# Two sixteen-group expert loops: one run of normalising steps for the last three groups, with sixteen zero products on TensorE between them

## The chip, the cores and the metric

The kernel runs on one core of a Trainium2 chip. The metric is device time in microseconds (us) of one execution. Several executions were timed without the profiler, and one more was taken with the hardware profiler; every row in this document comes from that one.

## The reference, cut to what matters

The model is a short stack over x of shape 2 x 1024 x 128: a gated feed-forward part, attention, the same feed-forward part again, a mixture of 16 experts, a linear (delta-rule) attention, and the same mixture of experts again. The change touches only the mixture, which is run twice:

```python
logits = x_flat @ Wr + br
topk_w, topk_idx = jax.lax.top_k(softmax(logits), 2)
h = x_flat @ W1[e] + b1[e]
h = _layernorm(h, g1, be1)         # over 128 hidden features
h = gelu(h)
expert_out = h @ W2[e] + b2[e]
y_flat = sum over the two chosen experts of topk_w * expert_out
```

Only the rows that chose an expert are computed for it.

## The kernel before, in words

**Rows into tiles.** The 2048 rows of x are two halves of 1024. In each half every row is sent twice (once for each of its two experts) into a buffer in which each expert's rows begin at a multiple of 128. That makes at most 31 tiles of 128 rows a half, each of one expert. GpSimd (POOL) sends the rows with indirect DMAs (line 1171) and, when the experts are done with a half, fetches them back with sixteen indirect DMAs (`moe_pool_fetch`, line 1186, the DMA at 1198), which VectorE adds to x (`moe_vector_add`, lines 1445 and 1450).

**Groups.** Four tiles are a group, the last of a half has three, so a half has 8 groups and the two halves, run as one loop, 16. This text counts them from 0 to 15 within a loop; group 15 has three tiles. The loop is there twice: the first expert loop ends at 429 us of the profiled execution, the second at 664 us. In the code `last` is one behind the last group in the functions of TensorE and ScalarE (`last - 3` is group 13) and the last group itself in that of VectorE.

**The steps of a group**, by the code's names:

- `turn_in` (PE, line 1243): the rows are transposed into PSUM; ScalarE copies them out (`rows`, 1341).
- `hidden` (PE, 1260): products with the first expert weights into one of four PSUM banks, 2 to 5, the bank by the group number modulo 4.
- `summed` (DVE, 1395): `bn_stats` of each tile in that bank. Then `rstds` (DVE, 1402 to 1412, and `rsqrt`, 235 to 245): one over the root of the variance, in sixteen instructions on a few numbers for each row, each waiting for the one before. Then `scaled` (DVE, 1419): the bank times that number, into SBUF.
- `turn` (PE, 1268): the scaled tiles are transposed back; it waits for `scaled`.
- `gelu` (ACT, 1351): four activations with the expert's scale and bias.
- `out` (PE, 1283 and 1285): the bias by one product of 512 columns, then products with the second expert weights.
- `out_in` (ACT, 1360): the copy out of PSUM, then `store`, a DMA that ScalarE issues (1222).

**Order on the engines.** Each engine runs the order written out for it. TensorE: for groups 0 to 12 `turn`, `turn_in` of the group four later, `hidden` of the group three later, `out`. So `hidden` of group 15 stands between `turn` and `out` of group 12. Behind the loop stand `turn` 13, `turn` 14, `out` 13, `turn` 15, `out` 14, `out` 15. ScalarE's tail: `gelu` 13, store 12, `gelu` 14, `out_in` 13, `gelu` 15, store 13, `out_in` 14, store 14, `out_in` 15, store 15. VectorE takes groups in sets, and each set has one run of the sixteen steps: group 0 alone (interleaved with the routing of the second half), then the pairs 1 and 2, 3 and 4, to 13 and 14, and at last group 15 alone: nine runs a loop. Within a set all `summed` come first, then the run, then all `scaled`.

**What follows a loop.** POOL waits for the stores of the second half and fetches its rows. Behind the first loop two of those sixteen fetches stand ahead of POOL's power step for the next norm (line 254), for which VectorE waits (line 285); then the linear attention begins. Behind the second loop the fetches, the additions and the stores of the result end the kernel.

**Zero products.** `keep_clock` (line 204) issues products of 128 x 128 zeros with 128 x 512 zeros into a bank that nothing reads. The kernel has 148 of them, none inside the tails of the loops.

The tail of TensorE's order, before:

```python
for u in range(u0, last - LEAD):      # LEAD = 3
    turn(u)
    if u + LEAD + 1 < last:
        turn_in(u + LEAD + 1)
    hidden(u + LEAD)
    ...
    out(u)
turn(last - 3)
turn(last - 2)
out(last - 3)
turn(last - 1)
out(last - 2)
out(last - 1)
```

Of the kernel before, what the change touches and what calls it, by code (L numbers as in the profile page):

```python
# [17 lines left out]
ALU = mybir.AluOpType  # L18
AX = mybir.AxisListType

P = 128
# [36 lines left out]
def build(nc, A):  # L58
    with ExitStack() as ctx:
# [36 lines left out]
        ps = ctx.enter_context(nc.psum_tensor("ps", [P, 8, 512], F32))  # L96
# [20 lines left out]
        def arena_f(at, *shape):  # L117
            n = 1
            for d in shape:
                n *= d  # L120
            v = arena[:, at:at + n]
            names = "abcd"[:len(shape)]
            if len(shape) == 1:
                return v
            return v.rearrange("p (" + " ".join(names) + ") -> p " + " ".join(names),
                               **{k: d for k, d in zip(names, shape)})
# [77 lines left out]
        def keep_clock(pe, bank, n):  # L204

            for _ in range(n):
                pe.matmul(ps[:, bank, :], zerob[:, 0:P], zerob[:, :], start=True, stop=True)  # L207

        def bc(ap, shape):
            return ap.to_broadcast(shape)  # L210
# [788 lines left out]
        t_xt = arena_f(14336, 2, 512)  # L999
        t_z = arena_f(15360, 4, 4, P)  # L1000
        t_a = arena_f(17408, 2, 512)
        t_ss = arena_f(18432, 2, 8, 6)
        t_rs = arena_f(19472, 2, 8)

        TURN_IN_BANKS = (0, 1)
        HIDDEN_BANKS = (2, 3, 4, 5)
# [32 lines left out]
        def tiles_in(g):  # L1039
            return min(4, NTL - 4 * (g % NGR))  # L1040
# [191 lines left out]
        def moe_tensor(pe, pair, between):  # L1232
            u0 = NGR * pair[0].i
            last = u0 + 2 * NGR
            where = {}

            def turn_in(u):
                m, g = pair[(u - u0) // NGR], (u - u0) % NGR
                pe.wait_ge(t.xg[g], 16 * (m.i + 1))
                if u >= u0 + 2:  # L1240
                    pe.wait_ge(t.xtc, u - 1)
                for j in range(tiles_in(g)):
                    ins = pe.transpose(ps[:, TURN_IN_BANKS[u % 2], j * P:(j + 1) * P], t_xg[:, m.b, g, j, :], cc("ident"))  # L1243
                ins.then_inc(t.xt, 1)

            def hidden(u):
                m, g = pair[(u - u0) // NGR], (u - u0) % NGR
                k = tiles_in(g)
                if g == 0:
                    pe.wait_ge(m.tab, m.i + 1)  # L1250
                regs = [pe.alloc_register(f"e{u}_{j}") for j in range(4)]
                pe.load(regs, r_tab[m.b][0:1, 4 * g:4 * g + 4])
                at = [pe.snap(r, min_val=0, max_val=(NE - 1) * P) for r in regs]
                where[u] = regs, at
                pe.wait_ge(t.xtc, u + 1)
                if u >= u0 + 4:
                    pe.wait_ge(t.z, u - 3)
                bank = HIDDEN_BANKS[u % 4]
                for j in range(k):
                    ins = pe.matmul(ps[:, bank, j * P:(j + 1) * P], t_xt[:, u % 2, j * P:(j + 1) * P],  # L1260
                                    w1[:, :, :].rearrange("c e f -> c (e f)")[:, bass.ds(at[j], P)], start=True, stop=True)
                ins.then_inc(t.h, 1)

            def turn(u):
                g = (u - u0) % NGR
                pe.wait_ge(t.z, u + 1)
                for j in range(tiles_in(g)):
                    ins = pe.transpose(ps[:, turn_bank(last - u), j * P:(j + 1) * P], t_z[:, u % 4, j, :], cc("ident"))  # L1268
                ins.then_inc(t.zt, 1)

            def out(u):
                m, g = pair[(u - u0) // NGR], (u - u0) % NGR
                k = tiles_in(g)
                pe.wait_ge(t.ac, u + 1)
                bank = out_bank(last - u)
                if u == last - 1:
                    pe.wait_ge(t.yc, u - 1)
                elif u >= u0 + 1 and u != last - 2:
                    pe.wait_ge(t.yc, u)
                regs, at = where.pop(u)  # L1280
                if g == 0:
                    pe.wait_ge(m.brow, 48 * m.turn)
                pe.matmul(ps[:, bank, :], pick[:, g, :], brow[:, m.b, :, :], start=True, stop=False)  # L1283
                for j in range(k):
                    ins = pe.matmul(ps[:, bank, j * P:(j + 1) * P], t_a[:, u % 2, j * P:(j + 1) * P],  # L1285
                                    w2[:, :, :].rearrange("c e f -> c (e f)")[:, bass.ds(at[j], P)], start=False, stop=(j == k - 1))
                ins.then_inc(t.y, 1)
                for r in regs:
                    pe.free_register(r)

            def counts_read(m):
                pe.wait_ge(m.pick, m.i + 1)
                pe.wait_ge(m.gsel, m.i + 1)

            pe.wait_ge(pair[0].slot, pair[0].i + 1)
            counts_read(pair[0])
            pe.wait_ge(s_w1, 1)
            turn_in(u0)
            keep_clock(pe, HIDDEN_BANKS[3], 2)
            hidden(u0)  # L1300
            turn_in(u0 + 1)
            between(0)
            turn_in(u0 + 2)
            hidden(u0 + 1)
            turn_in(u0 + 3)
            hidden(u0 + 2)
            between(1)
            keep_clock(pe, HIDDEN_BANKS[3], 6)
            pe.wait_ge(pair[1].slot, pair[1].i + 1)
            for u in range(u0, last - LEAD):  # L1310
# [4 lines that stand above are left out]
                if u == u0:  # L1315
                    counts_read(pair[1])
                out(u)
            turn(last - 3)
            turn(last - 2)
            out(last - 3)  # L1320
            turn(last - 1)
            out(last - 2)
            out(last - 1)

        def turn_bank(left):
# [62 lines left out]
        def moe_vector_tiles(dve, vs, pair, slots, behind):  # L1388
            u0 = NGR * pair[0].i

            def summed(u):
                dve.wait_ge(t.h, u + 1)
                at, pos = place(u)
                for j in range(tiles_in(u)):
                    ins = nc.vector.bn_stats(t_ss[:, at, pos + j, :], ps[:, HIDDEN_BANKS[u % 4], j * P:(j + 1) * P])  # L1395
                ins.then_inc(t.ss, 1)

            def place(u):

                return (u + 1) // 2 % 2, 4 * ((u + 1) % 2)  # L1400

            def rstds(first, last):

                at, pos = place(first)
                k = 4 * (last - first) + tiles_in(last)
                st = t_ss[:, at, pos:pos + k, :]
                v, d = small[:, 19, 0:k], small[:, 15, 0:k]
                nc.vector.scalar_tensor_tensor(out=v, in0=st[:, :, 2], scalar=P * EPS, in1=st[:, :, 5], op0=ALU.add, op1=ALU.add)
                yield vs.mark(nc.vector.tensor_tensor(d, st[:, :, 1], st[:, :, 4], ALU.subtract))
                yield vs.mark(nc.vector.scalar_tensor_tensor(out=d, in0=d, scalar=0.25, in1=d, op0=ALU.mult, op1=ALU.mult))  # L1410
                yield vs.mark(nc.vector.scalar_tensor_tensor(out=v, in0=v, scalar=1.0 / P, in1=d, op0=ALU.mult, op1=ALU.add))
                yield from rsqrt(vs, t_rs[:, at, pos:pos + k], v, k, at=16, ti=1)

            def scaled(u):
                k = tiles_in(u)
                at, pos = place(u)
                if u >= u0 + 4:
                    dve.wait_ge(t.zt, u - 3)
                nc.vector.tensor_tensor(
                    t_z[:, u % 4, 0:k, :], ps[:, HIDDEN_BANKS[u % 4], 0:P * k].rearrange("p (j f) -> p j f", f=P),  # L1420
                    bc(t_rs[:, at, pos:pos + k].unsqueeze(2), [P, k, P]), ALU.mult).then_inc(t.z, 1)

            last = u0 + 2 * NGR - 1
            for u in range(u0 - 1, last + 1, 2):
                groups = range(max(u, u0), min(u + 1, last) + 1)
                for v in groups:
                    summed(v)
                dve.wait_ge(t.ss, groups[-1] + 1)
                if u < u0:
                    vs.finish_both(slots, Chain(rstds(groups[0], groups[-1])))  # L1430
                else:
                    vs.finish(Chain(rstds(groups[0], groups[-1])))
                for v in groups:
                    scaled(v)
            behind()
# [1067 lines left out]
```

## Time and profile before

| what | value |
|---|---|
| runs without the profiler | 692.04, 692.24, 696.5 us; median 692.24 |
| profiled execution, its own time | 697.18 us |
| span in it, first to last instruction | 695.4 us |
| PE busy | 515.7 us, 74% of the span |
| DVE busy | 461.3 us, 66% |
| ACT busy | 314.3 us, 45% |
| POOL busy | 163.7 us, 24% |
| mean granted clock of TensorE | 0.865 |

Shares of the chain that ended last: PE 42%, DVE 21%, issue 11%, another core or an unknown queue 10%, ACT 7%, POOL 4%, DMA 3%.

How to read it: a share of busy time is a mean over stages with different limits, so it does not say what a change in one stage is worth. For that one reads, in the stage itself, which wait ends last. The granted clock is a share of TensorE's full 2.4 GHz; a stretch has 1.00 or 0.50 (1.2 GHz), and a window over both something between. In a timeline a row is a start, a duration from the first start to the last end of that many merged instructions, the engine and line, and in brackets the idle time ahead of it with its releaser.

### The profile page before, as it was taken

To read this page: it belongs to the slowest core of one execution; us is meant where nothing else is said; L and a number is where in the kernel's file an instruction comes from. 1 tells how busy PE (TensorE), PEld (TensorE's weight loads), DVE (VectorE), ACT (ScalarE), POOL (GpSimd) and SP (SyncE) were. 2 spreads that over 40 slices of the span, in tenths; PEclk is the share of its full clock that TensorE was granted. 3 is DMA by queue.
4 is the path that set the end of the run, shared out by engine and by line. 5 is a ranking of instruction groups with operands and counts; after the bars stand their busy time and mean duration, and the time that the engine had idled before them with its cause. 6 is when DMAs were issued, how large, how long until landed. Compare 5 with 4: busy or idle time off the path is not lost.

```text
span 695.4 us, 9369 instructions
## 1 busy us (share of the span) xinstructions
PE 515.7 (74%) x3072; PEld 281.6 (41%) x3072; DVE 461.3 (66%) x1226; ACT 314.3 (45%) x613; POOL 163.7 (24%) x206
## 2 busy tenths in 40 slices
PE   7779899999999989956629748769868481795520
PEld 3532322222222224434427636636534351674410
DVE  5987989888888755666537717676776373473522
ACT  2555467677767778431136526612420020673410
POOL 5010200000011000172630341710005256007135
PEclk9889999999999999995959958878988696797675
DMA  5028000593400200045137322100000051523232
GB/s 183 1 54 167 3 0 20 129 229 117 124 3 5 57 2 1 0 162 140 39 111 229 81 69 75 46 13 1 0 1 33 21 144 60 143 82 80 58 91 72
DMA packets 55773, 49.48 MB, mean 71 GB/s; under 512 B 5406, under 2 KB 47918, under 8 KB 55342
## 3 DMA queue, kind: packets, MB, share of 16 engines
q1 hardware_dynamic: 34974, 31.21, 16.8%
q0 software_dynamic: 4368, 9.54, 5.2%
q10 hardware_dynamic: 16384, 8.13, 4.3%
q8 instruction: 26, 0.43, 0.3%
q14 instruction: 21, 0.17, 0.1%
HBM read 25.90 MB, written 20.60 MB: 67 GB/s over the span
## 4 chain that ended last, share of the span: by engine, by line
PE 42%; DVE 21%; issue 11%; another core or an unknown queue 10%; ACT 7%; POOL 4%; DMA 3%; SPq 1%; POOLq 0%; ACTq 0%; DVEq 0%
PE ps L819 7%; DVE arena L867 7%; PE ps L809 6%; PE ps L766 6%; PE ps L1285 5%; ACT arena L1351 4%; POOL arena L1198 2%; PE ps L1283 2%; PE ps L1260 2%; PE ps L1631 1%; PE ps L1268 1%; DVE arena L1889 1%; POOL small L254 1%; PE ps L207 1%
## 5 line engine op out<-in xcount | busy, mean ns | idle before, releaser
L867 DVE TENSOR_REDUCE arena<-ps 128x1 f32<-128x1024 f32 x128 | 150.9, 1218 | 26.2 <-PE ps L766 25.8
L932 ACT ACTIVATE arena<-ps 128x512 f32<-128x512 f32 x256 | 138.6, 602 | 55.3 <-PE ps L809 52.9
L1198 POOL DMA_INDIRECT arena<-rows_out,route x64 | 61.5, 962 | 138.2 <-DMA rows_out<-arena 95.6
L809 PE MATMUL ps<-arena 99*128 99x512 bf16 x256 | 85.6, 383 | 1.4 <-ACT arena L932 1.0
L766 PE MATMUL ps<-arena 96*128 96x512 bf16 x256 | 77.0, 382 | 7.0 <-DVE arena L867 6.7
L1171 POOL DMA_INDIRECT rows_in<-xl,route x64 | 62.1, 970 | 62.5 <-DVE route L1123 44.3
L1395 DVE BATCH_NORM_STATS2 arena<-ps 128x6 f32<-128x128 f32 x124 | 27.4, 284 | 70.6 <-remote 47.0
L819 PE MATMUL ps<-arena 128*32 128x512 f32 x512 | 68.2, 605 | 1.9 <-ACT arena L928 1.3
L1283 PE MATMUL ps<-brow,pick 24*128 24x512 bf16 x32 | 13.6, 424 | 64.6 <-ACT arena L1351 58.5
L809 PEld LDWEIGHTS ps<-arena 99*128 99x128 bf16 x256 | 22.3, 97 | 73.2 <-ACT arena L932 48.6
L1351 ACT ACTIVATE arena<-ps,route 128x128 f32<-128x128 f32 x124 | 46.4, 461 | 9.5 <-remote 6.0
L254 POOL TENSOR_TENSOR small<-small,nhalf 128x8 f32<-128x8 f32 x11 | 18.2, 1656 | 134.6 <-DVE small L276 134.5
L207 PE MATMUL ps<-zerob 128*128 128x512 bf16 x148 | 42.4, 438 | 1.4 <-POOL zerob L2089 1.4
L1285 PE MATMUL ps<-w,arena 128*128 x248 | 41.7, 318 | 0.0
L1360 ACT ACTIVATE arena<-ps 128x512 f32<-128x512 f32 (+1 forms) x32 | 18.7, 584 | 50.8 <-PE ps L1285 30.6
L1260 PE MATMUL ps<-w,arena 128*128 x248 | 37.5, 297 | 4.9 <-ACT arena L1341 3.3
L766 PEld LDWEIGHTS ps<-arena 96*128 96x128 bf16 x256 | 22.0, 98 | 40.9 <-DVE arena L867 18.7
L1285 PEld LDWEIGHTS ps<-w,arena 128*128 128x128 f32 x248 | 35.0, 217 | 8.5 <-issue 8.5
L947 POOL CAST arena<-arena 128x16 bf16<-128x16 f32 x7 | 2.2, 320 | 150.0 <-issue 96.0
L1260 PEld LDWEIGHTS ps<-w,arena 128*128 128x128 f32 x248 | 33.6, 209 | 7.6 <-issue 7.2
L1341 ACT ACTIVATE arena<-ps,cst 128x512 f32<-128x512 f32 (+1 forms) x32 | 21.8, 684 | 28.6 <-PE ps L1243 13.6
L1283 PEld LDWEIGHTS ps<-brow,pick 24*128 24x128 bf16 x32 | 3.0, 92 | 71.2 <-issue 40.3
(280 smaller groups left out, 848.0 us busy)
## 6 DMA issues: line engine op xcount, KB each, us to landing
arena<-rows_in SPq DMA_DIRECT2D x28, 256.0 KB, 3.4
rows_out<-arena ACTq DMA_DIRECT2D x28, 256.0 KB, 2.6
rows_in<-zerob SPq DMA_DIRECT2D x2, 1920.0 KB, 10.9
arena<-att_parts SPq DMA_DIRECT2D x12, 256.0 KB, 8.7
arena<-in_consts SPq DMA_DIRECT2D x2, 1024.0 KB
arena<-zerob SPq DMA_DIRECT2D x1, 2048.0 KB, 9.0
arena<-att_parts SPq DMA_DIRECT2D x14, 128.0 KB, 8.2
att_parts<-arena SPq DMA_DIRECT2D x6, 256.0 KB
```

The lines of the kernel that those rows point to most:

```text
L207: pe.matmul(ps[:, bank, :], zerob[:, 0:P], zerob[:, :], start=True, stop=True)
L766: ins = pe.matmul(ps[:, bank + keys, :], a_qs[0:96, b, h, j * P:(j + 1) * P], a_ks[0:96, b, h, keys * 512:(keys + 1) * 512], start=True, s ...
L809: pe.matmul(ps[:, score_bank(n), :], a_ks[0:99, b, h0 + h4, i * P:(i + 1) * P], a_qs[0:99, b, h0 + h4, half * 512:(half + 1) * 512], start ...
L819: ins = pe.matmul(ps[32 * h4:32 * h4 + 32, VALUE_BANK, :], a_v[:, TB * b + i, h0 + h4, :], a_p[:, (4 * step + h4) % 16, :], start=(i == 0) ...
L867: nc.vector.tensor_reduce(a_nm[:, o % 2, k:k + 1], ps[:, bank:bank + 2, :].rearrange("p a b -> p (a b)"), AX.X, ALU.max, negate=True).then ...
L932: nc.scalar.activation(a_p[:, n % 16, :], ps[:, score_bank(n), :], ACT.Exp, scale=0.25).then_inc(a.ex, 1)
L1171: pool.indirect_dma_start(out=rows_in[b], out_offset=bass.IndirectOffsetOnAxis(ap=r_slot[b][:, k * TB + j:k * TB + j + 1], axis=0), in_=xl ...
L1198: pool.indirect_dma_start(out=t_yg[:, b, k, j, :], out_offset=None, in_=rows_out[b], in_offset=bass.IndirectOffsetOnAxis(ap=r_slot[b][:, k ...
L1260: ins = pe.matmul(ps[:, bank, j * P:(j + 1) * P], t_xt[:, u % 2, j * P:(j + 1) * P], w1[:, :, :].rearrange("c e f -> c (e f)")[:, bass.ds( ...
L1283: pe.matmul(ps[:, bank, :], pick[:, g, :], brow[:, m.b, :, :], start=True, stop=False)
L1285: ins = pe.matmul(ps[:, bank, j * P:(j + 1) * P], t_a[:, u % 2, j * P:(j + 1) * P], w2[:, :, :].rearrange("c e f -> c (e f)")[:, bass.ds(a ...
L1351: ins = nc.scalar.activation(t_a[:, u % 2, j * P:(j + 1) * P], ps[:, turn_bank(last - u), j * P:(j + 1) * P], ACT.Gelu, bias=r_sel[m.b][:, ...
```

## The change

VectorE's sets become group 0 alone, the pairs 1 and 2 to 11 and 12, and one set of groups 13, 14 and 15, so that a loop has eight runs of the sixteen steps, the last one over 11 tiles. The statistics and the results of a run get flat buffers of 16 places, in which the last set takes places 0 to 10. TensorE gets zero products, into the bank that was group 12's: ten behind `out` 12, four behind `turn` 14, two behind `out` 14. Both loops get this.

```diff
-        t_ss = arena_f(18432, 2, 8, 6)
-        t_rs = arena_f(19472, 2, 8)
+        t_ss = arena_f(18432, 16, 6)
+        t_rs = arena_f(19472, 16)
...
+            idle = HIDDEN_BANKS[(last - 4) % 4]
...
                 out(u)
+            keep_clock(pe, idle, 10)
             turn(last - 3)
             turn(last - 2)
+            keep_clock(pe, idle, 4)
             out(last - 3)
             turn(last - 1)
             out(last - 2)
+            keep_clock(pe, idle, 2)
             out(last - 1)
...
             def place(u):
 
-                return (u + 1) // 2 % 2, 4 * ((u + 1) % 2)
+                return 8 if u == last else 4 * ((u - u0 + 3) % 4) if u < last - 2 else 4 * (u - last + 2)
...
             last = u0 + 2 * NGR - 1
-            for u in range(u0 - 1, last + 1, 2):
-                groups = range(max(u, u0), min(u + 1, last) + 1)
+            together = [(u0,)] + [(u, u + 1) for u in range(u0 + 1, last - 2, 2)] + [(last - 2, last - 1, last)]
+            for groups in together:
                 for v in groups:
                     summed(v)
                 dve.wait_ge(t.ss, groups[-1] + 1)
-                if u < u0:
+                if groups[0] == u0:
                     vs.finish_both(slots, Chain(rstds(groups[0], groups[-1])))
                 else:
                     vs.finish(Chain(rstds(groups[0], groups[-1])))
```

The rest of the diff rewrites the indices of `summed`, `rstds` and `scaled` for the flat buffers.

## Rows read from the trace of the kernel before

**Rows 1.** Costliest groups: busy, mean ns, idle before and its main releaser
```profile
L1395 DVE BATCH_NORM_STATS2 arena<-ps 128x6 f32<-128x128 f32 x124 | 27.4, 284 | 70.6 <-remote 47.0
...
L1283 PE MATMUL ps<-brow,pick 24*128 24x512 bf16 x32 | 13.6, 424 | 64.6 <-ACT arena L1351 58.5
```

**Rows 2.** Chain that ended last, tail of the second loop: start, us, what
```profile
656.62 1.10 PE ps L1285 x8
...
658.24 0.45 ACT arena L1351
...
660.17 1.09 PE ps L1285 x8
...
661.91 1.09 PE ps L1285 x8
...
663.38 0.88 PE ps L1285 x6
...
664.80 3.01 DMA rows_out<-arena
```

**Rows 3.** Timeline of DVE, tail of the second loop and behind it
```profile
649.03 1.68 DVE L1395 BATCH_NORM_STATS2 arena<-ps 128x6 f32<-128x128 f32 x8 [15.28 <-remote]
650.74 0.17 DVE L1408 SCALAR_TENSOR_TENSOR small<-arena 128x8 f32<-128x8 f32 x1
...
653.85 1.29 DVE L1419 TENSOR_TENSOR arena<-ps,arena 128x512 f32<-128x512 f32 x2
655.53 0.69 DVE L1395 BATCH_NORM_STATS2 arena<-ps 128x6 f32<-128x128 f32 x3 [0.39 <-PE ps L1260]
656.26 0.16 DVE L1408 SCALAR_TENSOR_TENSOR small<-arena 128x3 f32<-128x3 f32 x1
...
659.30 0.56 DVE L1419 TENSOR_TENSOR arena<-ps,arena 128x384 f32<-128x384 f32 x1
...
676.91 0.61 DVE L1445 SCALAR_TENSOR_TENSOR x<-arena,route,x 128x128 f32<-128x128 f32 x2 [12.36 <-DMA arena<-rows_out,route]
```

**Rows 4.** Timeline of PE, tail of the second loop
```profile
654.43 1.07 PE L1260 MATMUL ps<-w,arena 128*128 x6
...
656.55 1.16 PE L1285 MATMUL ps<-w,arena 128*128 x8
657.54 1.04 PE L1268 MATMUL ps<-cst,arena 128*128 128x128 f32 x8
...
661.10 0.49 PE L1268 MATMUL ps<-cst,arena 128*128 128x128 f32 x3
```

**Rows 5.** Timeline of PE, zero products of line 207, ahead of the first loop
```profile
290.19 5.34 PE L207 MATMUL ps<-zerob 128*128 128x512 bf16 x24
...
324.98 4.45 PE L207 MATMUL ps<-zerob 128*128 128x512 bf16 x10
```

**Rows 6.** Windows: stretch, length, busy time by engine, granted clock, DMA share, GB/s
```profile
290.20:295.50 5.30, 5.30 (x26) 2.24 (x23) 4.92 (x25) 0.00 (x0) 0.86 (x1) 1.00 0.00 0
325.00:329.40 4.40, 4.40 (x13) 1.48 (x13) 4.02 (x16) 0.43 (x2) 0.00 (x0) 0.50 0.98 252
421.00:430.00 9.00, 7.14 (x48) 5.46 (x49) 8.31 (x37) 6.13 (x16) 0.00 (x0) 1.00 0.32 88
656.00:665.00 9.00, 6.80 (x45) 5.12 (x45) 7.86 (x35) 6.29 (x16) 0.00 (x0) 1.00 0.43 121
```

**Rows 7.** Timelines of DVE, PE and ACT, tail of the first loop and behind it
```profile
413.86 1.68 DVE L1395 BATCH_NORM_STATS2 arena<-ps 128x6 f32<-128x128 f32 x8 [15.00 <-remote]
...
420.20 0.69 DVE L1395 BATCH_NORM_STATS2 arena<-ps 128x6 f32<-128x128 f32 x3 [0.22 <-PE ps L1260]
...
422.38 1.04 PE L1268 MATMUL ps<-cst,arena 128*128 128x128 f32 x8
...
423.07 0.45 ACT L1351 ACTIVATE arena<-ps,route 128x128 f32<-128x128 f32 x1
...
436.48 0.17 DVE L285 SCALAR_TENSOR_TENSOR small<-small 128x8 f32<-128x8 f32 x1 [4.73 <-POOL small L254]
```

More of the change, by code:

```diff
@@ L1392, in summed, with rstds @@
                 dve.wait_ge(t.h, u + 1)
-                at, pos = place(u)
+                pos = place(u)
                 for j in range(tiles_in(u)):
-                    ins = nc.vector.bn_stats(t_ss[:, at, pos + j, :], ps[:, HIDDEN_BANKS[u % 4], j * P:(j + 1) * P])
+                    ins = nc.vector.bn_stats(t_ss[:, pos + j, :], ps[:, HIDDEN_BANKS[u % 4], j * P:(j + 1) * P])
                 ins.then_inc(t.ss, 1)
             def place(u):
-                return (u + 1) // 2 % 2, 4 * ((u + 1) % 2)
[L1402 to L1406, printed above, removed]
+                return 8 if u == last else 4 * ((u - u0 + 3) % 4) if u < last - 2 else 4 * (u - last + 2)
+            def rstds(first, end):
+                pos = place(first)
+                k = 4 * (end - first) + tiles_in(end)
+                st = t_ss[:, pos:pos + k, :]
                 v, d = small[:, 19, 0:k], small[:, 15, 0:k]
@@ L1411, in rstds @@
                 yield vs.mark(nc.vector.scalar_tensor_tensor(out=v, in0=v, scalar=1.0 / P, in1=d, op0=ALU.mult, op1=ALU.add))
-                yield from rsqrt(vs, t_rs[:, at, pos:pos + k], v, k, at=16, ti=1)
+                yield from rsqrt(vs, t_rs[:, pos:pos + k], v, k, at=16, ti=1)
             def scaled(u):
                 k = tiles_in(u)
-                at, pos = place(u)
+                pos = place(u)
                 if u >= u0 + 4:
@@ L1420, in scaled @@
                     t_z[:, u % 4, 0:k, :], ps[:, HIDDEN_BANKS[u % 4], 0:P * k].rearrange("p (j f) -> p j f", f=P),
-                    bc(t_rs[:, at, pos:pos + k].unsqueeze(2), [P, k, P]), ALU.mult).then_inc(t.z, 1)
+                    bc(t_rs[:, pos:pos + k].unsqueeze(2), [P, k, P]), ALU.mult).then_inc(t.z, 1)
             last = u0 + 2 * NGR - 1
-            for u in range(u0 - 1, last + 1, 2):
-                groups = range(max(u, u0), min(u + 1, last) + 1)
+            together = [(u0,)] + [(u, u + 1) for u in range(u0 + 1, last - 2, 2)] + [(last - 2, last - 1, last)]
+            for groups in together:
                 for v in groups:
```

## The prediction

> **What bounds the kernel now.** I read the shares of busy time first, and they settle nothing: no engine is full. Then the costliest groups of instructions, for the lines that the change touches. VectorE's statistics of the expert loops are 27.4 us of work with 70.6 us of idle time ahead of them, 47.0 of it put down to "remote", a releaser that the profile does not know [rows 1]; the bias product that opens each `out` has 64.6 us of idle time ahead of it, mostly behind ScalarE's gelu (L1351) [rows 1]. So the loops wait more than they work, and what one edit is worth has to be read from the tail itself. There I read the chain that ended last in order of time, and then the timelines of VectorE and TensorE.
>
> The reader is to see two things. First, from 656 us on the chain holds ScalarE and TensorE alone: `out` 12 ends at 656.62 + 1.10 = 657.72, `gelu` 13 starts at 658.24, and the products of `out` 13, 14 and 15 begin at 660.17, 661.91 and 663.38, the last store at 664.80 [rows 2]. VectorE is not in it. Second, VectorE is almost never idle in that stretch: a long wait of 15.28 us ends at 649.03, then come statistics of groups 13 and 14 (1.68 us), their run from 650.74, two `scaled` from 653.85, statistics of group 15 from 655.53 after only 0.39 us of waiting, its run from 656.26, its `scaled` at 659.30 [rows 3]. That engine works through a second run while TensorE and ScalarE finish groups 12 and 13. The first loop's tail has the same shape: a wait of 15.00 us that ends at 413.86, statistics of 15 at 420.20, `turn` 13 at 422.38, `gelu` 13 at 423.07 [rows 7].
>
> **The change part by part.** All terms are made against the profiled execution, 697.18 us with a span of 695.4, so 1.8 us lie around the span; the runs' median is 692.24, 4.94 us less. I work out a difference from rows and add it to either.
>
> *The run removed.* Sixteen steps. The run over 3 tiles takes 659.30 - 656.26 = 3.04 us, that over 8 takes 653.85 - 650.74 = 3.11 [rows 3]. Five more tiles cost 0.07, so three more than 8 cost some 0.04; I take 3.11 for 11 tiles and keep 3.0 to 3.5 as bounds. VectorE saves one run, 3.04 us a loop. But the shared run cannot start before the statistics of group 15, and these wait for `hidden` 15, which ends at 654.43 + 1.07 = 655.50 [rows 4]. That time does not move: `hidden` 15 stands behind `out` 11 and `turn` 12, which the change leaves alone. So the statistics of 14 end at 649.03 + 1.68 = 650.71 and VectorE then sits idle for 4.8 us, where before it made the pair's run. What is queued behind that wait is everything it still owes to groups 13, 14 and 15.
>
> *Group 13 becomes late (second loop).* Statistics of 15 end at 655.53 + 0.69 = 656.22, the run goes from 656.26 to 659.37, `scaled` 13 takes half of 1.29 (two take that [rows 3]) to 660.02, `scaled` 14 to 660.66, `scaled` 15 (0.56) to 661.2, against 659.86 before. `turn` 13 was free to go at 657.54 [rows 4]; now it waits until about 660.05. Four transposes take 0.60 us: eight take 1.04 and three 0.49 [rows 4], so each more is 0.11. `gelu` 13 can start at 660.66 instead of 658.24 [rows 2]: 2.42 us later. From there on the chain is the old one: `out` 13 behind `gelu` 13, and so on in the same distances, since `scaled` 14 and 15 are there before their turns (15's turn came at 661.10 [rows 4] and comes 2.4 later, at 663.5, behind 661.2).
>
> *First loop.* 420.20 + 0.69 + 0.04 + 3.11 + 0.65 + 0.02 + 0.60 = 425.31 for `gelu` 13, against 423.07 [rows 7]: 2.24 us later.
>
> *The zero products.* 24 of them took 5.34 us at a granted clock of 1.00, 10 took 4.45 at 0.50 [rows 5, 6]: 0.22 and 0.445 us each. Both tails are granted 1.00 now [rows 6], so I take 0.22. The ten start where `turn` 13 started and end 2.2 us later: 657.54 + 2.2 = 659.7, in front of 660.05, and 422.38 + 2.2 = 424.6, in front of 424.7. They lie in the new wait, with 0.1 to 0.3 us to spare. The four take 0.9 us behind `turn` 14, to about 662.0; `out` 13 waits for `gelu` 13, which from 658.24 to `out` 13's products at 660.17 took 1.93 with the bias product in it, so it comes not before 662.2. Hidden, with 0.2 to spare. The two have no such cover: `out` 14 ends at 661.91 + 1.09 = 663.00 and `out` 15 followed at once (its products at 663.38 behind a bias product of 0.38) [rows 2]. They cost 0.44 a loop. If the cover is gone (the low clock) see the rivals.
>
> *Costed at nothing.* The flat buffers change addresses alone. VectorE's later end (by 1.3 us) is hidden: behind the first loop it waits 4.73 us for POOL's step, which stands behind fetches that wait for the last store [rows 7], and behind the second 12.36 us for the fetched rows [rows 3]. Both of these waits move with the last store, so the delay of a loop is passed on whole.
>
> *A rule against the row.* VectorE's rows show that a step costs the same over 3 and over 8 tiles (3.04 and 3.11 us a run [rows 3]). The Trainium skill, "VectorE: DVE Perf Modes", section "Rules for kernel authors", tells authors of chained operations to make the number of operations small, which is what the change does, and the trace agrees on the price of a step. By that rule alone two runs fewer would be a gain of 6.1 us; the rows put the removed run beside TensorE's chain, and the sum goes by them.
>
> *Sum.* Second loop 2.42 + 0.44 = 2.86, first loop 2.24 + 0.44 = 2.68, together 5.5 us. Profiled: 697.18 + 5.5 = 702.7. Against the median: 692.24 + 5.5 = **697.8 us**, 0.8% slower.
>
> **The rivals.**
>
> 1. *The low clock makes the zero products stick out.* Place: the three stretches of zero products, if TensorE is at 1.2 GHz there. For it: a long wait lies just ahead of each tail [rows 3, 7], and where the clock was 0.50 ten took 4.45 us [rows 5, 6]. Against it: 1.00 in both tails [rows 6], and the products themselves add work. Price: the ten end at 657.54 + 4.45 = 662.0, 1.95 us behind `scaled` 13; the four take 1.78 instead of 0.9, behind transposes that are slower too, and come out some 1.2 us behind `gelu` 13; the two cost 0.89, 0.45 more. 3.6 us more a loop: 701.4 with one loop, 705.0 with both. The Trainium skill, "TensorE: Matmul & The Clock Gate", section "What happens when you issue a matmul", says that products keep program order and only weight loads are pulled ahead, so that `turn` 13 could not pass them; no row of before shows a transpose behind such products in these tails.
>
> 2. *Not slower: the removed run was on the path.* Place: `turn` 15. Were VectorE the last one there, its 3.04 us a loop would come off the end: 692.24 - 6.1 + 0.9 (the two products, twice) = 687.0. For it: VectorE's dense work in the tail. Against it: `scaled` 15 ends at 659.86 and its `turn` came at 661.10 [rows 3, 4], 1.2 us of slack, and group 13 is needed first. It decides only where `hidden` 15 is done before the statistics of 14 are, that is 4.8 us earlier than the rows have it.
>
> 3. *One loop's delay is swallowed.* The linear attention behind the first loop could hold a wait on something that doesn't move. Then only the second loop counts: 692.24 + 2.86 = 695.1. For it: a few hundred us of mixed waits follow. Against it: the first thing that follows waits for POOL's step behind the fetches [rows 7].
>
> 4. *The long wait moves.* The 15.00 and 15.28 us have no known releaser [rows 3, 7]. If they hang on the place of instructions in their streams (TensorE gets 32 more a loop with their weight loads, VectorE 16 fewer), a few us may come or go, either way: 692 or below, or 703. Against it: both loops have the same wait within 0.3 us, though they lie at different places of the streams.
>
> **How the numbers follow.** Forecast 0.60 (its own range 694.5 to 700.5, from the bounds of the run and a change of the clock somewhere in the stages behind), rival 1 0.13, rival 2 0.08, rival 3 0.12, rival 4 0.07. Of two measured medians of this kernel, about 1% apart is what can be told from no change; that is 6.9 us, or 685.3 and 699.2. Slower by more: a quarter of the forecast (0.15), rival 1 (0.13), a part of rival 4 (0.03), together 0.31. Faster by more: little of rivals 2 and 4, 0.05. Within 1%: 0.64. The range from 692.0 to 702.5 leaves out rival 2, the lower part of 4 and rival 1 in both loops, some 0.18.
>
> **What the changed profile would show.** If the steps are right: `bn_stats` of groups 13 and 14 followed by an idle time of some 4.5 us that ends with TensorE's L1260; one run of 16 steps over 11 tiles of about 3.1 us; `turn` 13 some 2.3 us behind `out` 12's end with the ten products between; `gelu` 13 with an idle time of 2 to 3 us ahead of it, released by L1268; the last store some 2.8 us later behind the end of `hidden` 15 than now (664.80 - 655.50 = 9.3, so 12.1). If instead ten products stand ahead of a `turn` 13 whose `scaled` is long done, rival 1 holds. The prediction is wrong if `hidden` 15 ends before the statistics of 14 do, or if the long wait is gone or doubled.

## The result, and the profile after

The changed kernel took 702.3 us (median of 10 runs, 697.96 to 707.24) against 693.47 for the kernel before on the same chip (10 runs): a ratio of 1.0125, 95% interval 1.0085 to 1.0165, which on 693.47 is 8.7 us with ends at 5.9 and 11.4. It is slower, as forecast; the forecast was 5.5 us more, a little below that interval. A second set of runs on another chip (run `e5_change_again`, below) gave 1.0076, interval 1.0046 to 1.0106, or 5.3 us on 700.98. Together the two intervals reach from 3.2 to 11.4 us. The profiled execution of the changed kernel took 705.37 us with a span of 703.6, 8.2 above that of before.

The measure that this section and the experiments use is the tail of a loop: from the start of the bias product (L1283) that opens `out` 11 to the issue of the last store, both read from the timelines. The columns between are the distances from one bias product to the next.

| kernel, loop | out 11 to 12 | 12 to 13 | 13 to 14 | 14 to 15 | 15 to last store | tail |
|---|---|---|---|---|---|---|
| before, first | 5.07 | 3.55 | 1.74 | 1.47 | 1.81 | 13.64 |
| before, second | 5.05 | 3.56 | 1.73 | 1.48 | 1.80 | 13.62 |
| changed, first | 5.06 | 8.03 | 1.73 | 1.83 | 1.81 | 18.46 |
| changed, second | 5.06 | 6.20 | 1.73 | 1.84 | 1.80 | 16.63 |

The tails are 4.82 and 3.01 us longer, together 7.83 of the 8.2 us. The other stretches moved by -0.65 (ahead of the first tail), +1.81 (between the tails) and -0.79 us (behind the second), together 0.4. In the changed kernel VectorE's statistics have 80.9 us of idle time ahead of them, 10.3 more than in [rows 1], and the part with an unknown releaser is 47.0 as before:

```profile
L1399 DVE BATCH_NORM_STATS2 arena<-ps 128x6 f32<-128x128 f32 x124 | 27.5, 285 | 80.9 <-remote 47.0
```

The chain of the second loop's tail, in order of time (start, us, what), answers to [rows 2]. VectorE is now in it: `scaled` 13, `turn` 13, `gelu` 13, and the two zero products (L207) ahead of `out` 15:

```profile
665.40 0.70 DVE arena L1423
...
666.15 0.68 PE ps L1268 x4
...
666.85 0.43 ACT arena L1355 x2
...
671.62 0.43 PE ps L207 x2
...
673.79 2.05 DMA rows_out<-arena
```

The timelines of VectorE, TensorE and ScalarE in the same tail answer to [rows 3, 4]:

```profile
655.74 0.89 DVE L1399 BATCH_NORM_STATS2 arena<-ps 128x6 f32<-128x128 f32 x4 [9.83 <-remote]
...
660.41 1.06 PE L1260 MATMUL ps<-w,arena 128*128 x6
...
661.51 0.69 DVE L1399 BATCH_NORM_STATS2 arena<-ps 128x6 f32<-128x128 f32 x3 [4.88 <-PE ps L1260]
662.24 0.18 DVE L1412 SCALAR_TENSOR_TENSOR small<-arena 128x11 f32<-128x11 f32 x1
...
663.53 2.32 PE L207 MATMUL ps<-zerob 128*128 128x512 bf16 x10
...
665.40 1.75 DVE L1423 TENSOR_TENSOR arena<-ps,arena 128x512 f32<-128x512 f32 x3
666.15 1.25 PE L1268 MATMUL ps<-cst,arena 128*128 128x128 f32 x8 [0.30 <-DVE arena L1423]
666.85 0.46 ACT L1355 ACTIVATE arena<-ps,route 128x128 f32<-128x128 f32 x1 [2.53 <-PE ps L1268]
667.24 1.03 PE L207 MATMUL ps<-zerob 128*128 128x512 bf16 x4
...
669.73 0.49 PE L1268 MATMUL ps<-cst,arena 128*128 128x128 f32 x3
```

The reader is to see the new wait of 4.88 us for `hidden` 15 (L1260), the run over 11 tiles of 665.40 - 662.24 = 3.16 us, the ten products, which are done 0.30 us before `turn` 13 may go, and `gelu` 13, for which ScalarE now waits 2.53 us behind that turn. In the first loop the same products end late. Timelines of its tail, the rows that answer to [rows 7], and under them the windows (granted clock in the third column from the end):

```profile
420.13 0.69 DVE L1399 BATCH_NORM_STATS2 arena<-ps 128x6 f32<-128x128 f32 x3 [5.25 <-PE ps L1260]
...
420.94 2.08 PE L1285 MATMUL ps<-w,arena 128*128 x8
422.81 3.59 PE L207 MATMUL ps<-zerob 128*128 128x512 bf16 x10
...
424.03 1.75 DVE L1423 TENSOR_TENSOR arena<-ps,arena 128x512 f32<-128x512 f32 x3
...
426.23 1.04 PE L1268 MATMUL ps<-cst,arena 128*128 128x128 f32 x8
```

```profile
421.00:426.00 5.00, 5.00 (x18) 2.95 (x18) 4.49 (x21) 0.60 (x1) 0.00 (x0) 0.56 0.00 0
426.00:434.00 8.00, 7.12 (x46) 4.81 (x44) 6.73 (x30) 5.64 (x14) 0.00 (x0) 1.00 0.32 93
656.00:660.90 4.90, 3.74 (x16) 3.31 (x17) 0.63 (x4) 2.42 (x7) 0.00 (x0) 0.50 0.19 54
661.00:674.00 13.00, 11.04 (x66) 6.79 (x64) 9.66 (x38) 7.40 (x19) 0.00 (x0) 1.00 0.42 117
```

`scaled` 13 is done near 424.7 (a third or so of 1.75 behind 424.03), and `turn` 13 goes at 426.23, when the ten products let it. `out` 12 took 2.08 us there; in [rows 4] it took 1.16. The clock was 0.50 up to there and came back in the midst of the products; in the second loop it was back by 661.

### The profile page after: what moved, and what is told of

It is laid out like the page before. It is cut to its first block, busy times and chain, and to the rows that moved or that the text cites. A ratio compares the mean times of both kernels' runs of the same rounds, so it can differ in the third digit from the quotient of the medians.

```text
span 703.6 us, 9399 instructions
## 1 busy us (share of the span) xinstructions
PE 519.8 (74%) x3104; PEld 281.4 (40%) x3104; DVE 456.6 (65%) x1194; ACT 314.6 (45%) x613; POOL 164.3 (23%) x206
## 4 chain that ended last, share of the span: by engine, by line
PE 45%; DVE 21%; another core or an unknown queue 11%; issue 8%; ACT 7%; POOL 4%; DMA 2%; SPq 0%; POOLq 0%; ACTq 0%; DVEq 0%
PE ps L819 8%; DVE arena L867 6%; PE ps L809 6%; PE ps L766 6%; PE ps L1285 5%; ACT arena L1355 4%; PE ps L207 2%; POOL arena L1198 2%; PE ps L1260 2%; PE ps L1283 2%; PE ps L1635 2%; PE ps L1268 1%; POOL small L254 1%; PE ps L1243 1%
## 5 line engine op out<-in xcount | busy, mean ns | idle before, releaser
L1399 DVE BATCH_NORM_STATS2 arena<-ps 128x6 f32<-128x128 f32 x124 | 27.5, 285 | 80.9 <-remote 47.0
L1283 PE MATMUL ps<-brow,pick 24*128 24x512 bf16 x32 | 13.8, 431 | 65.5 <-ACT arena L1355 59.0
L207 PE MATMUL ps<-zerob 128*128 128x512 bf16 x180 | 50.8, 430 | 1.4 <-POOL zerob L2093 1.4
L1260 PE MATMUL ps<-w,arena 128*128 x248 | 36.9, 295 | 3.8 <-ACT arena L1345 3.2
L1260 PEld LDWEIGHTS ps<-w,arena 128*128 128x128 f32 x248 | 33.2, 208 | 6.2 <-issue 5.9
L1283 PEld LDWEIGHTS ps<-brow,pick 24*128 24x128 bf16 x32 | 3.0, 92 | 72.5 <-issue 39.5
```

## The experiments

Each kernel was timed against the kernel before on the same chip, e8 with a single execution. The tails are those of the one profiled execution of each kernel, so a tail says nothing of how often its clock came out that way in the timed runs.

**e1: the shared run without the products.**

```diff
-            keep_clock(pe, idle, 10)
...
-            keep_clock(pe, idle, 4)
...
-            keep_clock(pe, idle, 2)
```

> The shared run of groups 13 to 15 stays, the sixteen zero products go. Measure: from the product that opens out 11 to the issue of the last store, 13.6 us in both loops before, 18.5 (first) and 16.6 (second) after the change. Theory (group 13's scaled waits for hidden 15, the products lie mostly inside that wait): both tails 16.0 us when the clock is back by out 12, gelu 13 idle some 2.4 us ahead released by L1268, total 4.7 us above the kernel before; if the clock stays at 0.50 through out 12 and 13 without the products, up to 3 us more in that loop. Rival (the products alone cost the time): tails 13.6, total as before.

Measured: 713.24 us against 696.89, ratio 1.022 (1.0165 to 1.0275); tails 19.77 and 20.44. Far above both expectations. `out` 12 to 13 is 6.25 and 6.92, and every distance behind it is at the low clock: 3.18, 2.54 and 2.74 in both loops. TensorE's timeline in the second loop, then the windows:

```profile
667.62 1.16 PE L1285 MATMUL ps<-w,arena 128*128 x8
671.52 1.97 PE L1268 MATMUL ps<-cst,arena 128*128 128x128 f32 x8 [2.73 <-DVE arena L1419]
...
674.76 2.08 PE L1285 MATMUL ps<-w,arena 128*128 x8
```

```profile
668.00:670.00 2.00, 0.78 (x7) 0.59 (x6) 1.66 (x11) 0.60 (x1) 0.00 (x0) 0.99 0.02 4
670.00:683.00 13.00, 9.87 (x36) 7.31 (x36) 6.94 (x23) 5.74 (x14) 0.00 (x0) 0.50 0.37 102
```

The clock had come back for `out` 12 (1.16 us). Then the new wait left TensorE idle for 2.73 us (2.52 in the first loop), the clock fell to 0.50 at 670, and it stayed there to the last store: `out` 13 took 2.08. The tails are 6.1 and 6.8 us longer than those of the kernel before, where the wait itself is some 2.4 a loop. Behind the first loop the clock was still 0.50 from 437 to 448. So the wait for group 13 costs twice, once itself and once through the clock; the products pay for the second.

**e2: the products without the shared run.** The sixteen products of the change are put into the kernel before; VectorE's sets stay as they were.

```diff
+            keep_clock(pe, idle, 10)
             turn(last - 3)
             turn(last - 2)
+            keep_clock(pe, idle, 4)
             out(last - 3)
             turn(last - 1)
             out(last - 2)
+            keep_clock(pe, idle, 2)
```

> The sets of VectorE as before, only the sixteen zero products put in. Theory: group 13 is ready when turn 13 comes, so nothing hides the ten products: 2.2 us at a granted 1.00 or 4.45 at 0.50, plus 0.44 or 0.89 for the two, so tails of 16.2 us, or 18.5 in a loop whose clock is still low; total 5 to 7 us above before. The two parts of the change then overlap: their sum (9.7 us or more) is more than the change costs. Rival (the products are free and only hold the clock): tails 13.6, total as before or up to 1.5 us below.

Measured: 698.62 us against 696.89, ratio 1.0037 (1.0003 to 1.0072); tails 16.11 and 16.10. TensorE's timeline in the second loop:

```profile
659.68 1.16 PE L1285 MATMUL ps<-w,arena 128*128 x8
660.67 2.32 PE L207 MATMUL ps<-zerob 128*128 128x512 bf16 x10
662.83 1.04 PE L1268 MATMUL ps<-cst,arena 128*128 128x128 f32 x8
```

`turn` 13 waits for nothing but the products and comes 2.16 us behind the place where they start: the tails are as the theory had them (16.2). The expected total, 5 to 7 us more, was missed: over the whole kernel the timed runs show 2.6 us (0.2 to 5.0), less than the 5.0 of the two profiled tails. Where the rest went is not shown.

**e3: the wait without the shared run.** As e1, but the last set makes two runs again, all behind the three statistics.

```diff
+                if groups[-1] == last:
+                    for run in ((last - 2, last - 1), (last,)):
+                        vs.finish(Chain(rstds(run[0], run[-1])))
+                        for v in run:
+                            scaled(v)
+                    continue
```

> No products; VectorE takes all statistics of groups 13, 14 and 15 first, but then makes two runs, over 8 and over 3 tiles, as many as before. Theory (the wait for hidden 15 costs, the number of runs hardly counts): gelu 13 is as late as with the shared run (2.4 us), turn 15 waits some 0.8 us more for its second run, tails 16.8 us, total 6.4 us above before. Rival (the wider shared run is what costs): tails near 13.6 to 14.4, total within 1.5 us of before. Against run e1 this prices the run that the change saves: 0.8 us a loop by the theory, 3.0 if it all lay on the path.

Measured: 708.58 us against 696.89, ratio 1.0167 (1.0116 to 1.0217); tails 19.67 and 20.39. Both expected lengths were missed, since the clock fell as in e1. Set beside e1 (19.77 and 20.44), with one run more a loop the tail is no longer. VectorE's second run, and `turn` 15 on TensorE:

```profile
668.76 0.15 DVE L1408 SCALAR_TENSOR_TENSOR small<-arena 128x3 f32<-128x3 f32 x1
...
671.78 0.56 DVE L1419 TENSOR_TENSOR arena<-ps,arena 128x384 f32<-128x384 f32 x1
...
673.42 0.85 PE L1268 MATMUL ps<-cst,arena 128*128 128x128 f32 x3
```

The second run takes 3.02 us (671.78 - 668.76), and `scaled` 15 ends at 672.34, 1.1 us before group 15's turn. So at this clock the run that the change saves is worth nothing, and what the shared run waits for is the cost. That is shown at a granted 0.50 alone, where TensorE and with it `turn` 15 are late. At 1.00 it would be a little: e3 needed 4.79 us from its first `scaled` (667.55) to the end of `scaled` 15; put behind the changed kernel's 665.40 that makes 670.19, against a `turn` 15 at 669.73 there. By this estimate, which no run tests, the shared run saves some 0.5 us a loop against two runs behind the same wait. Against the kernel before it saves nothing, as `scaled` 15 was there 1.24 us before its turn (659.86 and 661.10, [rows 3, 4]).

**e4: five products instead of sixteen.**

```diff
-            keep_clock(pe, idle, 10)
+            keep_clock(pe, idle, 5)
...
-            keep_clock(pe, idle, 4)
...
-            keep_clock(pe, idle, 2)
```

> As the changed kernel, but five zero products ahead of turn 13 instead of ten and none behind turn 14 and out 14. Theory: five take 1.1 us at 1.00 and 2.2 at 0.50, so they end inside the wait for group 13 (2.3 to 2.5 us) at either clock: tails 16.0 us in both loops, total 4.7 us above before and some 3 to 4 below the changed kernel if the ten were met by the low clock there in one loop. Rival (the ten are needed to bring the clock back): a tail of 17 us or more with 0.50 in out 13 and 14.

Measured: 702.76 us against 696.89 (medians 5.9 apart), ratio 1.0145 (1.009 to 1.02); tails 16.99 and 16.18. Its first loop had the low clock through `out` 12, as the changed kernel's first profile had:

```profile
424.18 2.34 PE L207 MATMUL ps<-zerob 128*128 128x512 bf16 x5
426.31 1.23 PE L1268 MATMUL ps<-cst,arena 128*128 128x128 f32 x8
```

Five at that clock end some 0.3 us behind `scaled` 13 (near 426.0), and the distance from `out` 12 to 13 is 6.93 us where ten made it 8.03. The clock held through `out` 13, 14 and 15 (distances 1.73 and 1.48), so the rival falls. So 1.1 us of the changed kernel's first tail were products that outlasted the wait, and the last two products bought nothing here. In the second loop, at 1.00, the distance is 6.12 with five products and was 6.20 with ten. The expected first tail (16.0) and total were missed: the ratio makes 10.1 us (6.3 to 13.9) where 4.7 was expected. Whether five are better than ten in the whole kernel is not resolved, since the interval holds the changed kernel's ratio.

**e5: the changed kernel again.**

> The changed kernel once more, for a second look at its tails and a second ratio. In the first look its tails (out 11 to last store) were 18.5 us in the first loop, where the granted clock was 0.50 through out 12 and most of the ten products, and 16.6 in the second, where it was 1.00 from out 12 on. Theory (where the clock comes back differs from execution to execution): each tail is either 16.6 or 18.5 us, not necessarily in the same loop as before, and the total is 6 to 9 us above before. Rival (the change itself keeps the clock low in the first loop): 18.5 and 16.6 again, the same loop.

Measured: 706.57 us against 700.98, ratio 1.0076 (1.0046 to 1.0106); tails 15.75 and 16.67. The total, 5.3 us more (3.2 to 7.4), is near the lower end of what was expected. From `out` 12 to 13 it is 5.96 and 6.23, so in this execution the ten products met a granted 1.00 in both loops; the first tail is shorter still because the clock rose during `out` 11 (4.41 to `out` 12 instead of 5.06). The rival falls: the change does not keep the clock low in the first loop.

**e6 and e7: the long wait filled, without and with the change.** Forty products a loop, twenty ahead of `out` 10 and twenty ahead of `out` 11, in both kernels.

```diff
+                if u in (last - 6, last - 5):
+                    keep_clock(pe, HIDDEN_BANKS[u % 4], 20)
                 out(u)
```

> The kernel before, with twenty zero products ahead of out 10 and twenty ahead of out 11 in each loop, inside the long wait where TensorE sits idle and its clock falls to 0.50. Theory: the clock is 1.00 at out 11, which takes 1.5 us instead of 2.6, and turn 12 is 0.45 us shorter, so tails of 12.1 us instead of 13.6; total 3 us below before, and 1 us more where out 10 gains too. Rival (the wait ahead of out 10 is too short for the products, or the clock does not hold): tails 13.6, total up to 5 us above before.

> The changed kernel with the same forty products a loop in the long wait. Theory (what the change costs beyond 2.9 us a loop is the low clock under the ten products): both tails 15.0 us, that is 2.9 above the same filling without the change, total 5.7 us above it and some 3 above before; the ten products take 2.2 us in both loops. Rival (the first loop's tail is longer for another reason): first tail 17 us or more at a granted 1.00.

Measured: tails 12.13 and 12.14 without the change, 14.90 and 14.89 with it. The bias products of `out` 12 and 13 in the first loop, in e6 and then in e7:

```profile
427.12 0.39 PE L1283 MATMUL ps<-brow,pick 24*128 24x512 bf16 x1 [0.98 <-ACT arena L1353]
...
430.68 0.38 PE L1283 MATMUL ps<-brow,pick 24*128 24x512 bf16 x1 [1.22 <-ACT arena L1353]
```

```profile
428.30 0.39 PE L1283 MATMUL ps<-brow,pick 24*128 24x512 bf16 x1 [0.98 <-ACT arena L1357]
...
434.26 0.39 PE L1283 MATMUL ps<-brow,pick 24*128 24x512 bf16 x1
```

At one and the same clock the change costs 2.77 and 2.75 us a loop: `out` 12 to 13 5.96 instead of 3.56, which is 2.40 for the late group 13, and `out` 14 to 15 1.84 instead of 1.48, which is 0.36 for the two products. Both kernels were slower in all, and that was not expected: 710.57 and 713.15 against 700.98, ratios 1.0133 (1.0085 to 1.018) and 1.0168 (1.012 to 1.0216). The two medians are 2.6 us apart where 5.7 was expected; with six runs each and more than 3 us of interval either way, that neither bears out nor contradicts the 5.5 us of the tails. TensorE's timeline in e6 shows why both were slower:

```profile
398.26 3.58 PE L207 MATMUL ps<-zerob 128*128 128x512 bf16 x15
403.39 0.59 PE L207 MATMUL ps<-zerob 128*128 128x512 bf16 x2 [1.55 <-issue]
405.52 0.58 PE L207 MATMUL ps<-zerob 128*128 128x512 bf16 x1 [1.54 <-issue]
406.93 0.59 PE L207 MATMUL ps<-zerob 128*128 128x512 bf16 x1 [0.83 <-issue]
409.73 0.58 PE L1283 MATMUL ps<-brow,pick 24*128 24x512 bf16 x1 [2.21 <-issue]
```

After some fifteen, products for which the profile shows no wait go out one or two at a time, up to 1.55 us apart, and push `out` 10 and everything behind it. POOL's fetches run there from 392.6 to 412.3.

**e8: POOL's fetches behind the loop.** The rows of the first half are fetched only after the last `out_in`.

```diff
+            pool.wait_ge(t.yc, 2 * NGR)
             moe_pool_fetch(pool, m3[0])
...
+            pool.wait_ge(t.yc, 4 * NGR)
             moe_pool_fetch(pool, m5[0])
```

> The kernel before, with POOL's sixteen fetches of the first half held back until the last out_in of the loop; everything is still computed. It asks what the wait of 15 us ahead of the statistics of group 13 is. Theory G (POOL's indirect DMAs keep TensorE's signals from VectorE and ScalarE): the wait is gone in both loops, groups 13 to 15 follow at 3.6 us each, the loops end some 15 us earlier, and the fetches come behind them, 20 us more each: total 5 to 15 us above before. Theory I (the place of the instructions in their streams): waits of 15 us stay where they were and the total is 35 to 40 us above before.

Measured, one execution: 714.63 us against 700.98. The 15 us in the loop are gone, and the groups follow one another without a break. Timelines of TensorE and VectorE, first loop and behind it:

```profile
399.68 0.39 PE L1283 MATMUL ps<-brow,pick 24*128 24x512 bf16 x1 [0.32 <-ACT arena L1351]
...
403.23 0.38 PE L1283 MATMUL ps<-brow,pick 24*128 24x512 bf16 x1 [0.40 <-ACT arena L1351]
...
406.79 0.39 PE L1283 MATMUL ps<-brow,pick 24*128 24x512 bf16 x1 [0.98 <-ACT arena L1351]
...
412.49 0.90 PE L1268 MATMUL ps<-cst,arena 128*128 128x128 f32 x3 [0.67 <-DVE arena L1419]
...
425.25 0.61 DVE L1445 SCALAR_TENSOR_TENSOR x<-arena,route,x 128x128 f32<-128x128 f32 x2 [12.81 <-DMA arena<-rows_out,route]
...
430.24 0.61 DVE L1445 SCALAR_TENSOR_TENSOR x<-arena,route,x 128x128 f32<-128x128 f32 x2 [3.73 <-DMA arena<-rows_out,route]
...
431.65 1.09 PE L1560 MATMUL ps<-cst,x 128*128 128x128 f32 x4 [13.61 <-issue]
```

`out` 10, 11 and 12 follow at 3.6 us. Theory I falls, and so much of theory G holds: without the fetches in the loop the long wait is gone. The first loop ends 11.0 us earlier (418.60 and 429.64), not 15: without the wait VectorE is late, so that `turn` 15 waits 0.67 us for it, and the clock falls in the same place in both loops, where `out` 13 takes 1.16 us and `out` 14 2.08. No idle time of TensorE from `out` 10 to the end of the loop is longer than 1.21 us there. The 13.61 us behind the loop are another kind of wait: these products transpose x, and line 1558 holds them until VectorE has added half of the fetched rows to it, which it does from 425.25 and from 430.24, as the fetches land. So e8 does not show whether the fetches hold up other engines at their new place.

**e9, e10 and e11: two edits to the kernel before.** e9 moves `turn` 13 ahead of `out` 12 and `gelu` 13 ahead of `out_in` 12; e10 puts eight products ahead of `out` 11; e11 does both.

```diff
+                if u == last - 5:
+                    keep_clock(pe, HIDDEN_BANKS[u % 4], 8)
+                if u == last - 4:                            # e9, e11
+                    pe.wait_ge(t.ac, u + 1)
+                    turn(last - 3)
                 out(u)
-            turn(last - 3)
...
+                if u == last - 4:                            # e9, e11, ScalarE
+                    gelu(last - 3)
                 out_in(u)
-            gelu(last - 3)
```

> The kernel before, with turn 13 moved ahead of out 12 on TensorE (behind a wait for gelu 12) and gelu 13 ahead of out_in 12 on ScalarE. Theory (the tail of the kernel before is the chain of ScalarE and TensorE, with group 13 ready early, which is what the change gives up): gelu 13 starts under out 12, some 1.4 us earlier, and of that 0.7 us a loop are left at the end, because out 13 then waits for out_in 12: tails 12.9 us instead of 13.6, total 1.4 us below before, less than a median here can tell. Rival (VectorE's last run bounds the tail): tails 13.6, with turn 15 waiting for L1419.

> The kernel before, with eight zero products ahead of out 11 alone, where TensorE waits 5.6 us. Theory A (an instruction of TensorE that falls into POOL's fetches is issued late, as the filled wait ahead of out 10 showed, while one behind them is not): two or three of the eight go out haltingly until the fetches have landed, the rest follow at 0.43 us, out 11 starts within 0.5 us of before; tails 12.1 to 13.7 us by where the clock comes back, total within 2 us of before. Theory B (any product in that wait pushes out 11 back): out 11 starts 3 us later against the end of the long wait, total 5 us above before.

> The kernel before with both edits of the last two runs: turn 13 ahead of out 12, and eight zero products ahead of out 11. Theory (they act at different places: the products on the clock at out 11, 1.5 us a loop, the early turn on the wait of gelu 13, 0.5 us a loop as measured): tails 11.5 to 11.7 us in both loops, against 12.1 to 12.3 with the products alone and 13.2 with the early turn alone at the high clock; total 1 to 5 us below before. Rival (with the clock up, VectorE's run for group 15 becomes the end): turn 15 waits for L1419 and the tails stay at 12.1.

Measured: e9 693.61 us against 695.82, ratio 0.9962 (0.9929 to 0.9995), tails 14.76 and 13.16; the first had a granted 0.50 through `out` 12. e10 695.78 against 695.82, ratio 1.0013 (0.9975 to 1.005), tails 12.13 and 12.28. e11 694.47 against 694.46, ratio 1.0 (0.9971 to 1.0028), tails 11.66 and 14.75; in the second the clock was not back in time. e10's products, first loop:

```profile
407.99 0.39 PE L207 MATMUL ps<-zerob 128*128 128x512 bf16 x1
410.11 0.58 PE L207 MATMUL ps<-zerob 128*128 128x512 bf16 x1 [1.73 <-issue]
412.21 2.72 PE L207 MATMUL ps<-zerob 128*128 128x512 bf16 x6 [1.52 <-issue]
415.11 0.39 PE L1283 MATMUL ps<-brow,pick 24*128 24x512 bf16 x1 [0.17 <-ACT arena L1353]
```

As theory A has it, two go out haltingly, six follow at once, and `out` 11 starts when `gelu` 11 lets it. e9's second tail is 0.46 us shorter than before, where 0.7 was expected, and its first is longer, at the low clock. e11's first tail is as expected, its second and its total are not. e9 alone lies below the kernel before by more than its interval, by 0.05 to 0.7%; since e11 holds the same edit and does not, I take no version as settled.

## Why the prediction was right, and where it was not

**The statistics of 15 do not move.** Right. `hidden` 15 ends at 661.47, 0.75 us before `out` 12 starts (before: 655.50, and 0.73 us), and VectorE idles 4.88 and 5.25 us for it (forecast 4.8).

**The run over 11 tiles.** It took 3.16 and 3.17 us (424.03 - 420.86 in the first loop), forecast 3.11.

**Group 13 late.** `out` 13 comes 2.40 us later in e7 against e6 in both loops, and 2.64 in the changed kernel's second loop; forecast 2.24 and 2.42. Eight turns take 1.25 us and not 1.04 where the second four wait for `scaled` 14. The wait and the ten products lie over each other: the products alone put `out` 13 back by 2.1 us (5.67 instead of 3.55 in e2), the wait with five products by 2.56 (6.12 in e4's second loop), both together by 2.40 to 2.64.

**The removed run is worth nothing.** Forecast, and against the kernel before so, by the slack of 1.24 us at `turn` 15. e3 against e1 shows it for the low clock; at 1.00, behind the same wait, it is worth some 0.5 us a loop by the estimate given there.

**The products.** The four are covered, the two cost 0.36 us (forecast 0.44). The ten are where the forecast failed: "Both tails are granted 1.00 now, so I take 0.22" did not hold in the first loop of the profiled execution, where the ten took 3.59 us and let `turn` 13 go 1.5 us late; e4 with five gave 1.1 of that back. This is rival 1 in one loop, at a smaller price: 4.82 - 2.77 = 2.05 us more than the tail's change at the high clock (e7 against e6), where I had put 3.6. Of that, 1.1 us are the products beyond the wait (8.03 and 6.93), and 0.97 is `out` 12 at the low clock (6.93 in e4 and 5.96 in e5 and e7), which the change does not settle: the same kernel had it at 0.50 in one profile and at 1.00 in another. So by the tails the change costs 5.5 us with the clock back in both loops (2.77 + 2.75 by e6 and e7), and some 2 more for each loop that misses it.

**The size.** The two sets of timed runs, 8.7 us (5.9 to 11.4) and 5.3 us (3.2 to 7.4), lie around these 5.5 and 7.5 us. How often a loop misses the clock in runs without the profiler is not known, so what makes the sets differ stays open. The median of the first set, 702.3 us, is nearer to rival 1 in one loop (701.4) than to the forecast (697.8), and it is 1.25% slower, which the prediction had held less likely (0.31) than a change within 1% (0.64). That it lies within the range of 692.0 to 702.5 owes something to luck; the mechanism of the wait does not.

**Passed on whole.** Right. Behind the first loop the last store comes 4.17 us later (433.81 and 429.64) and POOL's step of line 254, that VectorE waits for in [rows 7], at 438.92 instead of 434.76, 4.16 later. `out` 11 of the second loop starts later still, at 657.16 instead of 651.18, so nothing was swallowed on the way, and rival 3 falls.

**What I had not asked** is what the shared run costs without the products. I took the clock of the tail for given; e1 shows that the new wait takes it away unless products fill it, and wait and clock together cost 15.3 us (11.5 to 19.2). Here the Trainium skill, "TensorE: Matmul & The Clock Gate", section "Why this matters for your kernels", speaks for the products, since by its advice TensorE is to be kept from long idle gaps between bursts of products. The trace agrees in kind but not in length: the idle times ahead of the low clock, 2.73 and 2.52 us in e1 and at most 1.21 in e8, are shorter than the gap that the section warns of, and here the measurement decides. The wait itself stays with the products too, and with it the change is slower than the kernel before.

**Rival 4.** The long wait stayed: 15.10 us in the first loop; in the second it came in two parts, 5.76 us ahead of the statistics of 13 and 9.83 ahead of those of 14. From the start of POOL's first fetch to the end of the wait it is 22.7 us before (626.34 to 649.03) and 22.8 after (632.95 to 655.74). By e8 it hangs on these fetches.

## What to carry to other kernels

Before two runs of small steps are merged, look at what the merged run has to wait for: here 3.04 us of work that lay beside the critical chain were saved, and a wait of 2.4 us a loop was put into it. A new wait on TensorE is to be priced with the clock that it may cost everything behind it; filling it with zero products is cheap only if they end inside the wait at the low clock too, so count them by that. And in a tail that is a chain of two engines, look for a link that can start earlier before relieving an engine that has slack: e9's second tail gained 0.46 us that way, though its gain in the whole kernel is not settled.

## What the runs showed that I had not expected

POOL's sixteen fetches (20 us of issue) hold up the other engines for some 15 us, although none of them waits for a fetched row: VectorE waits 15.28 us for statistics of group 13, whose products had long ended, and TensorE's zero products go out up to 1.55 us apart in e6. That the wait leaves the loop with the fetches is shown by e8; by which path they hold the engines up is not.

The granted clock of the same stretch of code differed between executions. `out` 12 of the first loop had 0.50 in the changed kernel's first profile, in e4 and in e9, and 1.00 in e5. In e1 it fell again right behind the 2.73 us for which TensorE was idle, and stayed at 0.50 through a stretch in which TensorE went on working; in the kernel before, whose TensorE has no such idle time there, it stayed at 1.00 [rows 6]. But a long idle time is not needed for it: in both loops of e8 the clock fell with none above 1.21 us, and the kernel before has one of 1.21 in the same place and kept 1.00. What decides between the two, in one and the same kernel too, is left open.
